# The last three items of a four-layer graph network on eight cores, with an order of work written out by hand

## The diff under test

Nothing that is computed changes except the place of two constants. The order and the engines change:

- `LAG[REL]` is 5. `finish`, `scale_and_offset`, the residual and its statistics, and the store work on `item(5)` instead of `item(6)` in every relational step. `ctx_scale` works on `item(4)`, behind `add_bias`, instead of on `item(5)` ahead of it. `z_scale` stands ahead of `add_bias`.
- `ctx_scale` has three operations instead of four: root of the variance, sum with `denom`, inverse. The factor 384/383 goes into the sum as its root, and 1e-3 goes into `guard`.
- Steps 17 and 18 are written out in a function `end(s)` for each engine, and steps 19 and 20 only store. value(46) moves from step 17 to step 18. In step 17, TensorE's transposed mask(45) stands between two parts of the features.
- Item 47 gets banks of its own for its value (3) and context (7). VectorE copies its value and adds the bias in one operation (`keep_lin`), without GpSimd. VectorE makes the sum and the inverse of its scale (`scale_of_last`) and its output (`finish_last`).
- GpSimd makes the masks of items 46 and 47 in step 17.

The core of the diff:

```diff
-    LAG = {DIGCN: 4, ATTN: 7, REL: 6}
+    LAG = {DIGCN: 4, ATTN: 7, REL: 5}
+        LAST_CTX_BANK, LAST_LIN_BANK = 7, 3
...
TensorE
                 elif n == 2:
                     pe.wait_ge(*centred.upto(0))
+                elif n == LAST:
+                    pe.wait_ge(*xt_lo_ready.upto(n))
                 elif centred.has(n - 1):
                     pe.wait_ge(*centred.upto(n - 1))
...
+                    pe.wait_ge(*((last_lin_kept, 1) if n == LAST else lin_kept.upto(n)))
...
+                    if s == RUN + 1:
+                        product(LAST - 2)
+                        features(LAST - 1, 1, range(C - 1))
+                        transpose_delta(LAST - 2)
+                        features(LAST - 1, 1, (C - 1,))
+                        context(LAST - 2)
+                    elif s == RUN + 2:
+                        product(LAST - 1)
+                        product(LAST)
+                        value(LAST - 1, 0, lin_bank(LAST - 1))
+                        transpose_delta(LAST - 1)
+                        value(LAST, 0, lin_bank(LAST))
+                        context(LAST - 1)
+                        transpose_delta(LAST)
+                        context(LAST)
...
ScalarE
+                    if s == RUN + 1:
+                        exponentials(LAST - 2)
+                        take_delta_t(LAST - 2)
+                        keep_features(LAST - 1, 1)
+                        finish(LAST - 3)
+                    elif s == RUN + 2:
+                        exponentials(LAST - 1)
+                        exponentials(LAST)
+                        keep_lin(LAST - 1)
+                        take_delta_t(LAST - 1)
+                        take_delta_t(LAST)
+                        finish(LAST - 2)
+                        finish(LAST - 1)
...
VectorE
+            def scale_of_last():
+                b = LAST % 2
+                dve.wait_ge(*ln_root.upto(LAST))
+                dve.wait_ge(*denom_ready.upto(LAST))
+                nc.vector.tensor_scalar(ln[:, b, 2:3], ln[:, b, 1:2], (float(D) / (D - 1)) ** 0.5, denom[:, b],
+                                        ALU.mult, ALU.add).then_inc(ln_sum.sem, 1)
+                dve.wait_ge(*ln_sum.upto(LAST))
+                nc.vector.reciprocal(ln[:, b, 6:7], ln[:, b, 2:3]).then_inc(last_scale, 1)
+                dve.wait_ge(last_scale, 1)
...
+            def finish_last(n):
+                dve.wait_ge(*zln_scale.upto(n))
+                dve.wait_ge(*z_mean.upto(n))
+                nc.vector.tensor_scalar(target(n), z_of(n), zmv[:, n % 2, 0:1], zln[:, n % 2, 1:2],
+                                        ALU.subtract, ALU.mult).then_inc(last_ready, 1)
...
+                def keep_lin(n):
+                    dve.wait_ge(*value_ready[0].upto(n))
+                    dve.wait_ge(*ctx_ready.upto(n - 2))
+                    nc.vector.tensor_tensor(lin_values[:, n % 2], bank[:, lin_bank(n), 0:D], layer_vector(n, 0), ALU.add
+                                            ).then_inc(last_lin_kept, 1)
...
+                    if s == RUN + 1:
+                        take_logits(LAST - 2)
+                        mask(LAST - 2)
+                        guard(LAST - 2)
+                        normalise(LAST - 3)
+                        take_context(LAST - 2)
+                    elif s == RUN + 2:
+                        take_logits(LAST - 1)
+                        take_logits(LAST)
+                        mask(LAST - 1)
+                        guard(LAST - 1)
+                        mask(LAST)
+                        guard(LAST)
+                        scale_and_offset(LAST - 2)
+                        residual(LAST - 2)
+                        keep_lin(LAST)
+                        z_statistics(LAST - 2)
+                        z_aggregate(LAST - 2)
+                        ctx_statistics(LAST - 1)
+                        ctx_aggregate(LAST - 1)
+                        ctx_statistics(LAST)
+                        ctx_aggregate(LAST)
+                        centre(LAST - 1)
+                        centre(LAST)
+                        scale_and_offset(LAST - 1)
+                        residual(LAST - 1)
+                        scale_and_offset(LAST)
+                        z_statistics(LAST - 1)
+                        residual(LAST)
+                        z_aggregate(LAST - 1)
+                        z_statistics(LAST)
+                        z_aggregate(LAST)
+                        finish_last(LAST)
...
GpSimd
-                    nc.gpsimd.tensor_scalar(at[0], var, float(D) / (D - 1), None, ALU.mult
-                                            ).then_inc(ln_step[0].sem, 1)
-                    pool.wait_ge(*ln_step[0].upto(n))
-                    nc.gpsimd.tensor_tensor(at[1], at[0], plus_half[:, :], ALU.pow).then_inc(ln_step[1].sem, 1)
...
+                    nc.gpsimd.tensor_tensor(at[1], var, plus_half[:, :], ALU.pow).then_inc(ln_root.sem, 1)
+                    if n == LAST:
+                        return
...
+                    if s == RUN + 1:
+                        make_masks(LAST - 1)
+                        make_masks(LAST)
+                        z_scale(LAST - 3)
+                        ctx_scale(LAST - 2)
+                    elif s == RUN + 2:
+                        add_bias(LAST - 1)
+                        z_scale(LAST - 2)
+                        ctx_scale(LAST - 1)
+                        ctx_scale(LAST)
+                        z_scale(LAST - 1)
+                        z_scale(LAST)
...
                     n = item(3)
                     if n is not None:
+                        make_masks(n)
+                    if item(5) is not None and item(5) // PAIRS in NORMED:
+                        z_scale(item(5))
+                    if n is not None:
                         add_bias(n)
-                    if item(4) is not None and item(4) >= LAST - 1:
+                    if item(4) is not None:
                         ctx_scale(item(4))
```

167 lines of the change are left out of this document (91 added, 76 removed).

## The program it belongs to

```python
for l in range(L):                                   # L = 2, D = 384
    m_left, m_right = h @ W_left[l].T, h @ W_right[l].T
    u_left = einsum('bih,bjh->bij', h, m_left) / temper      # temper = sqrt(384)
    u_right = einsum('bih,bjh->bij', h, m_right) / temper
    u = u_left * upper_and_diagonal(adj) + u_right * lower(adj transposed)
    delta = exp(u) * adj
    attention = delta / (sum(delta, axis=2) + 1e-10)
    h_lin = h @ W_lin[l].T + b_lin[l]
    ctx = attention @ h_lin
    h = relu((ctx - mean) / (std(ddof=1) + 1e-3) * ln_a[l] + ln_b[l])
```

## The kernel as it stood

| | us |
|---|---|
| median of 3 runs | 386.07 |
| lowest and highest run | 385.86 and 387.28 |
| the profiled execution | 387.16 |
| its span on the slowest core, core 0 | 385.4 |
| spans of the other seven cores | 382.9 to 384.3 |
| PE busy | 357.6 (93%) |
| DVE busy | 265.6 (69%) |
| POOL busy | 214.4 (56%) |
| ACT busy | 210.0 (54%) |

### One profiled run, no edit

How to read it: one execution, slowest core, us unless ns; L and a number is a source line. 1 busy time by engine, 2 the same in 40 slices (tenths; PEclk the granted TensorE clock), 3 DMA queues, 4 the chain that set the end, 5 groups by cost and what they waited for, 6 DMA issues and landing times.

```text
span 385.4 us, 9369 instructions; the slowest of 8 cores (382.9 to 385.4 us)
## 1 busy us (share of the span) xinstructions
PE 357.6 (93%) x3206; PEld 318.2 (83%) x3206; DVE 265.6 (69%) x738; ACT 210.0 (54%) x464; POOL 214.4 (56%) x413
## 2 busy tenths in 40 slices
PE   7898999999999889999999998988999999999960
PEld 4787898989899778999999997977899898989840
DVE  2558888889997877877776786554465664557584
ACT  3655585757663754545465755465555545363422
POOL 7045545466766532444455666666374554657775
PEclk9999999999999999999999999999999999999985
DMA  7971405222203113113121311423122000001102
GB/s 185 218 249 18 95 8 126 71 65 51 66 3 71 40 31 88 27 41 93 26 82 26 88 26 40 106 69 86 51 52 52 9 12 11 12 13 48 37 21 82
DMA packets 21119, 24.04 MB, mean 62 GB/s; under 512 B 11344, under 2 KB 18000, under 8 KB 21072
## 3 DMA queue, kind: packets, MB, share of 16 engines
q1 hardware_dynamic: 21072, 23.44, 23.7%
HBM read 18.62 MB, written 1.57 MB: 52 GB/s over the span
## 4 chain that ended last, share of the span: by engine, by line
PE 84%; ACT 3%; POOL 3%; DVE 3%; issue 3%; DMA 2%; SPq 1%; POOLq 0%; ACTq 0%; DVEq 0%
PE bank L486 59%; PE bank L520 4%; PE bank L565 3%; PE bank L766 3%; PE bank L680 3%; PE bank L697 3%; PE bank L569 3%; DMA w_raw<-in_weights 2%; PE bank L652 2%; PE bank L581 1%; ACT hidden_or_k L966 1%; ACT attn_work L930 1%; PE bank L544 1%; PE bank L713 1%; POOL zln L1497 1%
## 5 line engine op out<-in xcount | busy, mean ns | idle before, releaser
L486 PE MATMUL bank<-w_hi,xt_hi 128*128 128x384 f32 x240 | 86.8, 362 | 1.6 <-DVE w_lo L1067 1.4
L486 PE MATMUL bank<-xt_hi,w_hi 128*128 128x256 f32 x288 | 82.9, 288 | 0.0
L486 PE MATMUL bank<-w_hi,xt_lo 128*128 128x384 f32 x240 | 80.7, 336 | 0.0
L486 PE MATMUL bank<-w_lo,xt_hi 128*128 128x384 f32 x240 | 80.5, 336 | 0.0
L486 PE MATMUL bank<-xt_lo,w_hi 128*128 128x256 f32 x288 | 79.8, 277 | 0.0
L486 PE MATMUL bank<-xt_hi,w_lo 128*128 128x256 f32 x288 | 79.7, 277 | 0.0
L1052 DVE TENSOR_TENSOR xt_lo<-bank,xt_hi 128x384 fp32r<-128x384 f32 x48 | 26.6, 554 | 51.2 <-ACT whole_inputs L819 37.6
L486 PEld LDWEIGHTS bank<-xt_hi,w_hi 128*128 128x128 f32 x288 | 54.1, 188 | 3.2 <-issue 3.1
L1540 POOL TENSOR_TENSOR attn_work<-attn_work,vec 128x384 f32<-128x384 f32 x32 | 32.5, 1039 | 43.2 <-ACT attn_work L882 43.2
L486 PEld LDWEIGHTS bank<-xt_lo,w_hi 128*128 128x128 f32 x288 | 54.1, 188 | 0.0
L486 PEld LDWEIGHTS bank<-xt_hi,w_lo 128*128 128x128 f32 x288 | 54.1, 188 | 0.0
(11 more groups left out here) (138 smaller groups left out, 769.1 us busy)
## 6 DMA issues: line engine op xcount, KB each, us to landing
w_raw<-in_weights SPq DMA_DIRECT2D x18, 576.0 KB, 4.9
v_in<-v_kept_tile SPq DMA_DIRECT2D x64, 49.5 KB, 2.0
vec<-in_vectors SPq DMA_DIRECT2D x6, 288.0 KB, 4.7
normed<-in_x SPq DMA_DIRECT2D x8, 192.0 KB, 9.1
edges<-in_adj SPq DMA_DIRECT2D x48, 32.0 KB, 1.7
out<-normed SPq DMA_DIRECT2D x8, 192.0 KB, 1.9
vec<-in_vectors SPq DMA_DIRECT2D x2, 480.0 KB, 6.7
vec<-in_vectors SPq DMA_DIRECT2D x4, 192.0 KB, 5.9
```

What stands on the lines that cost most here:

```text
L486: last = nc.tensor.matmul(outp, l(c), r(c), start=(c == 0 and k == 0), stop=(c == C - 1 and k == 2))
```

## Timing with the edit

New time over old: 0.9963, so close to no change.

The changed kernel takes **384.81 us** (median of seven runs, 384.55 to 386.25) against 386.38 us for the kernel before in the same rounds (385.86 to 387.28). The ratio is 0.9963, with a 95% interval of 0.9949 to 0.9976: 0.9 to 2.0 us faster, with the middle at 1.4. That is a real gain, under the 1.93 us that the prediction set as the bound of no change, and little more than half of the 2.5 us forecast. It lies inside the stated range, outside the forecast's own range of 382.7 to 384.4, and inside the 384.1 to 385.5 that the prediction gave to its rivals (a) and (d).

A forecast was written before the change was run, and what follows sets the result against it. TensorE bounds until about 369 us, then VectorE and GpSimd carry the end in turns. With 0 from earlier steps, the end comes 2.5 us earlier: 386.07 - 2.5 = 383.6, own range 382.7 to 384.4, whole range 382.4 to 385.7.

The forecast's parts named there:

- (a): Tail: GpSimd operations stretch beside VectorE's, taking 1.1 of the 2.5 us, gain about 1.4; chance 0.29 together with (d).
- (d): Context(47): the freed bank does nothing, keep_lin(47) or the mask's copy holds it; 385.1 us; chance 0.29 together with (a).
- Steps before the last two: Relational steps before 17 and 18: ctx_scale in its own step just fits, 6.2 against 6.40 us; 0 taken, ends 0 to +0.3.
- Step 17 and the products: TensorE, step 17: without value(46), transpose(45) between features, both products start 1.14 us earlier, after 0.37 idle.
- So these hide, with ends 0 and +0.4 us: Step 18's front: masks, z_scale(44), finish(44) and exponentials are ready in time; a late transpose hides behind the bias.
- rival (b): Step 18: a late load of edges 47 delays it; landing 3 us late gives 386.6, slower; 0.09 with others of its sign.
- The bank and the clock: Context(47): own bank, no wait for centre(46), 1.06 us earlier; at 0.91 for its matmuls, statistics(47) 1.77 us earlier.
- Rival (c): Before context(47): the clock falls, its matmuls take 1.62, 0.45 us lost, 384.05; chance 0.62 together with the main forecast.
- The tail: VectorE and GpSimd from statistics(47) at 372.41 to the last output's end at 380.6 against 383.07: 2.5 us earlier.
- Ends 0 and +0.4 for the last transfer, 0 taken: Last stores: two outputs go out 0.7 us apart instead of 1.3; no loss taken, at most 0.4 us.
- The sign that the prediction gave for being wrong: End of the kernel: the last store's landing longer than 2.3 us, one of several signs against the forecast.
- The sum: Whole kernel: 2.5 us off the profiled 387.16 gives 384.7; off the median 386.07, 383.6.

The follow-up runs named there:

- the first experiment: The changed kernel with GpSimd making the masks of item 47 behind z_scale(44) in step 17 instead of ahead of it; 384.05 us, ratio 0.9933.
- the fourth experiment: The changed kernel with z statistics and aggregate of 46 ahead of scale(47) and residual(47) on VectorE; 384.26 us, ratio 0.9939.
- the third experiment: The changed kernel with the store of item 46 left out, its rows not written; 385.26 us, ratio 0.9969.

## Review

### Why the prediction came out as it did

**Steps before the last two: 0 taken, 0 measured.** The ctx_scale of each item in its own step costs nothing, and no core shows a longer step.

**Step 17 and the products: right.** Transpose(45) lies between feature matmuls. The products were forecast at +5.26 and come at +5.25, after an idle gap of 0.30 for the features that ScalarE keeps (0.37 forecast). Context(45) lies at +4.14 (forecast +4.16).

**"So these hide, with ends 0 and +0.4 us": the first step that failed.** The text had the chain right, a load of edges(47), two masks, z_scale(44), finish(44), exponential, mask, and even named it as rival (b) with a slower ending. It had the masks end at +5.9 and finish(44) at +7.8, and let the bias hide the rest. On the profiled core GpSimd can begin only at +5.38 (366.02), the masks end at +6.1 and finish(44) at +8.2; on core 6, whose load took 2.6 us and not the 2.0 of the sum, all of it is later still. On these two the transpose of 46 is 0.4 and 0.8 us late, value(47) behind it ends after the bias is there, and nothing hides it. On the other six the transpose is nearly in time and context(46) is released by the bias, as forecast, but it is this cover that gave way: the addition of the bias took 1.26 to 1.45 us and not the 1.00 of the sum, because the late masks had moved scale(45) up against it. Together this is a loss at the last output's end of 0.2 to 1.2 us against the +20.7 of the first experiment. That experiment gives it back: 0.76 us of the median. Rival (b) as priced, slower than before, did not come about, as no load was 2.5 us late; its mechanism, in small, starts both losses.

**The bank and the clock: right.** Context(47) is released by ScalarE's copy, 0.81 after its transpose, at full clock. Rival (c) fell, with 1.00 granted from 370 to 375 us, and rival (d) fell: context(47) lies at +11.98 and the experiment with one bank loses 0.76 us. The forecast for context(47) was +11.77 and it is +11.85 where the masks are in time.

**The tail: nearly right in size, with two misses that offset each other.** From statistics(47) to the end of the last output 8.19 us were forecast (+12.72 to +20.9) and 8.35 measured (+12.93 to +21.28) on the profiled core, 8.36 on core 6 and 7.87 to 7.89 on the other six. GpSimd needs 2.75 us from the start of z_scale(45) to the end of the inverse of 46, where 3.1 was taken (371.4 to 374.5). But the mean of 45 that starts it comes late: on seven cores one of VectorE's operations on item 45, the scale or the residual, met the addition of the bias and took 1.2 us and not 0.6, which no term of the sum has. On six cores VectorE is free just as the inverse ends; on the profiled core and core 6 it waits 0.55 and 0.59 for it. The last output took 0.48 where 0.4 was taken. The gain at the last output's end is 2.10 of 2.5 on the profiled core.

**Rival (a), collisions on GpSimd: right in kind, wrong in place, and its number by luck.** Its 1.4 us is what came out, but the operations it named don't stretch: the inverse of 46 is 0.55, the root of 47 0.55, z_scale(46) and z_scale(47) begin with 0.23 and 0.21. The inverse lies beside the centring, which reads PSUM, and z_scale(46) beside the statistics, which have one source, as the "against" of that rival said; the root of 47 began 0.14 us ahead of scale(46). Z_scale(46) does stretch once the order puts it beside scale and residual, to 0.55 and 0.84 in the fourth experiment. The collision that did cost in the changed kernel is one that the rival didn't name, the addition of the bias with scale(45). The Trainium skill (GPSIMD Engine Reference, Key points) names two-input SBUF instructions of VectorE as what contends with GpSimd for shared interfaces; both traces agree, with 0.23 and 0.55 beside the statistics and 0.55 and 0.84 beside scale and residual. One operation was longer without such a partner: the third of z_scale(47), for which nothing waits, took 0.45 where that of z_scale(46) took 0.26, beside `finish_last`, which reads one tensor.

**"Ends 0 and +0.4 for the last transfer, 0 taken": the second step that failed.** It priced the nearness of two stores, which is not what makes the landing longer (the third experiment has only one store and 2.8 to 2.9). What goes with it is a fetch of instructions 1.6 us behind the output's end. With it the landing is 2.1 to 3.0, and with none there 1.9 to 2.1, in the kernel before and in five experiments. The cost is 0.2 to 0.4 us on five cores and 1.15 on three. Why three cores get the long one stays open. The sign that the prediction gave for being wrong, a landing longer than 2.3, came true on those three.

**The sum.** 2.5 forecast; less 0 to 0.4 up to the last output's end on seven cores and 1.0 on the one where the load is latest (+21.92 for the forecast +20.9), less 0.2 to 1.15 behind the last output. From the start of step 17 to the end of the span a core took 25.5 to 25.8 us before and takes 23.5 to 25.4 after. The time is that of the slowest of eight cores, so a loss that differs from core to core comes in with its worst. Between 1.4 and 1.6 are left. The stated range holds this only because its ends had been drawn for other losses. How much each of the two takes of the median doesn't simply add up: mending the first alone gives 0.76 us back, mending the second alone 0.12.

### What to carry to other kernels

When a written-out order moves work ahead of something that was waiting, ask of each queue which instruction there waits for a load, and what stands behind it: an engine's queue should take up the work whose inputs are there first, and the load's consumer last. Price a possible loss by the spread between cores when the metric is the slowest, and not by one core's row. And before settling on an order for the tail of two items, put the earlier item's long latency (here GpSimd's scale) first and fill it with the later item's work, even if the two engines then slow each other by some tenths.

### What the runs showed of the hardware that was not expected

- **A fetch of instructions beside a store makes its landing longer**: 1.9 to 2.1 us without one behind the output's end, 2.1 to 3.0 with one 1.6 us behind it. Sixteen small instructions at the start of VectorE's program, with no buffer moved, took the fetch away and brought 1.9 on all eight cores.
- **64 bytes a partition of SBUF position cost 4.8 us**: 128x256 matmuls 0.120 us apart instead of 0.113 and weight loads of 191 ns instead of 188, with nothing else changed. Which of the moved buffers matters wasn't tried.
- **Contention runs both ways, and in these rows the operation that starts second is the longer one**: beside GpSimd's 128x384 addition of the bias (1.02 us) VectorE's scale of a 128x384 tensor took 1.23 us instead of 0.62 (370.01 and 375.93 above); where the scale had begun first, the addition took 1.26 to 1.45. The first delays the mean of 45 and with it GpSimd's inverse of 46, for which VectorE then waits 0.55 us; the second delays context(46). In the experiment with value(46) in step 17 a mask of 128x64 met the addition, took 0.80 instead of 0.22, and ended on the path.
